# First loads and key weights in three parts, epsilon as a statistics record, in an eight-core attention kernel

## The diff under test

The first group's context half is loaded first and by itself, its x half later. The key weights of all heads come in three loads and three `prep_m` parts: head pairs 0-1, 2-3 and 4-7; the third part uses banks 5 and 7. The first group's kn32 moves from ScalarE to VectorE, the keys take their low times high and high times high passes ahead of high times low, and the three idle matmuls ahead of the first keys go. The epsilon operations go: each statistics tile has a third record with count 0, mean 0 and a sum of squares of D x EPS, which the aggregation adds into the variance, and GpSimd takes the power straight from it. The step counts of the waits drop by one accordingly, and the rest of the PSUM places are renumbered. Behind these first calls, the engines' lists keep their order.

```diff
-CTX_AT = [(2, 0), (7, 1), (7, 5), (7, 8)]
-XF_AT = [(5, 0), (5, 1), (3, 5), (6, 9)]
-M_AT = [((0, 0), (1, 0)), ((3, 0), (4, 0))]
+CTX_AT = [(2, 0), (7, 2), (7, 6), (7, 9)]
+XF_AT = [(5, 1), (5, 2), (3, 5), (6, 9)]
+M_PARTS = [(0, 0, 2), (0, 2, 2), (1, 0, 4)]
+M_AT = [((0, 0), (1, 0)), ((3, 0), (4, 0)), ((5, 0), (7, 0))]
...
+M_BEGINS = [q * HP // 2 + first for q, first, _ in M_PARTS]
...
+        stats = sb("stats", [P, 2 * NT + 3 * NT, 9])
+        z_st = stats[:, 0:2 * NT].rearrange("p (g a j) k -> p g a j k", g=G, a=2)
+        c_st, o_st, d_st = (stats[:, (2 + k) * NT:(3 + k) * NT] for k in range(3))
...
-        def x_epsilon(add, g):
-            add(z_rs[:, g, 0], z_mv[:, g, 0, :, 1], x_steps[g], 4)
-
...
-            def load_kq(q):
-                sp.dma_start(kq_s[:, q], heads_kq[q].rearrange("a p h d -> p a h d")).then_inc(kq_loaded[q], 16)
-
-            load_xc(0)
+            def load_kq(part):
+                q, first, n = M_PARTS[part]
+                heads = slice(first, first + n)
+                sp.dma_start(kq_s[:, q, :, heads], heads_kq[q, :, :, heads].rearrange("a p h d -> p a h d")).then_inc(kq_loaded[part], 16)
+
+            sp.dma_start(xcs[:, 0, 1], xc[0, :, 1]).then_inc(ctx0_loaded, 16)
             load_kq(0)
             sp.dma_start(cols[:], cols_in).then_inc(cols_loaded, 16)
             load_kq(1)
+            sp.dma_start(xcs[:, 0, 0], xc[0, :, 0]).then_inc(xc_loaded[0], 16)
+            load_kq(2)
             load_xc(1)
             sp.dma_start(vf_s, heads_vf.rearrange("a p h d -> p a h d")).then_inc(vf_loaded, 16)
...
-            def prep_m(q, *freed):
-                pe.wait_ge(kq_loaded[q], 16)
+            def prep_m(part, *freed):
+                q, first, n = M_PARTS[part]
+                pe.wait_ge(kq_loaded[part], 16)
                 for par in range(2):
                     if freed[par]:
                         pe.wait_ge(*freed[par])
-                for hp in range(HP // 2):
+                for k in range(n):
                     for par in range(2):
-                        b, _ = M_AT[q][par]
-                        last = mm(bank[b][:, hp * D:(hp + 1) * D], half(kq_s, par)[:, q, 0, hp, :], half(kq_s, par)[:, q, 1, hp, :],
-                                  start=True, stop=True)
-                        if hp == HP // 2 - 1:
+                        b, _ = M_AT[part][par]
+                        last = mm(bank[b][:, k * D:(k + 1) * D], half(kq_s, par)[:, q, 0, first + k, :],
+                                  half(kq_s, par)[:, q, 1, first + k, :], start=True, stop=True)
+                        if k == n - 1:
                             last.then_inc(filled[b], 1)
...
             def keys(g, hp, freed):
 
                 to, done = place(KEYS_AT[g * HP + hp], freed)
-                if hp == 0:
+                if hp == 0 and g:
                     pe.wait_ge(kn_steps[g], 3)
-                if g == 0 and hp % (HP // 2) == 0:
-                    for par in range(2):
-                        pe.wait_ge(m_steps[2 * hp // HP][par], 2)
                 for par in range(2):
                     dst = to[:, par * GT:(par + 1) * GT]
+                    if g == 0 and hp in M_BEGINS:
+                        pe.wait_ge(m_steps[M_BEGINS.index(hp)][par], 2)
+                    if g == 0 and hp == 0 and par == 0:
+                        pe.wait_ge(kn_steps[g], 1)
                     mm(dst, m_lo[:, hp, par, :], kn_hi[:, g, :], start=True, stop=False)
-                    mm(dst, m_hi[:, hp, par, :], kn_lo[:, g, :], start=False, stop=False)
-                    last = mm(dst, m_hi[:, hp, par, :], kn_hi[:, g, :], start=False, stop=True)
+                    mm(dst, m_hi[:, hp, par, :], kn_hi[:, g, :], start=False, stop=False)
+                    if g == 0 and hp == 0 and par == 0:
+                        pe.wait_ge(kn_steps[g], 3)
+                    last = mm(dst, m_hi[:, hp, par, :], kn_lo[:, g, :], start=False, stop=True)
                 last.then_inc(done, 1)
...
-            warm_up(); prep_m(0, None, None); transpose_ctx(0, None); prep_m(1, None, None); project_ctx(0, None)
-            transpose_x(0, None); keep_warm(3, KEYS_AT[0], None); keys(0, 0, None); keys(0, 1, m_out(0, 1))
+            warm_up(); prep_m(0, None, None); transpose_ctx(0, None); prep_m(1, None, None); prep_m(2, None, None)
+            project_ctx(0, m_out(2, 0)); transpose_x(0, None); keys(0, 0, m_out(2, 1)); keys(0, 1, m_out(0, 1))
             keys(0, 2, m_out(0, 0)); keys(0, 3, m_out(1, 1)); keys(0, 4, ctx_out(0)); transpose_ctx(1, k_out(0))
             keys(0, 5, m_out(1, 0)); keys(0, 6, k_out(1)); project_ctx(1, xf_out(0)); transpose_x(1, x_out(0))
...
-            def m_high_half(q, par):
-                from_ = to_read(act, M_AT[q][par])
-                activation(m_hi[:, q * HP // 2:(q + 1) * HP // 2, par, :], by_head(from_), ACT.Copy, scale=SCALE0)\
-                    .then_inc(m_steps[q][par], 1)
+            def m_high_part(part, par):
+                n, at = M_PARTS[part][2], M_BEGINS[part]
+                from_ = to_read(act, M_AT[part][par])
+                activation(m_hi[:, at:at + n, par, :], by_head(from_[:, 0:n * D]), ACT.Copy, scale=SCALE0)\
+                    .then_inc(m_steps[part][par], 1)
...
-                activation(kn32[:, g, :], from_[:, 0:GT], ACT.Identity, bias=col(KB), scale=col(KG)).then_inc(kn_steps[g], 1)
+                if g:
+                    activation(kn32[:, g, :], from_[:, 0:GT], ACT.Identity, bias=col(KB), scale=col(KG)).then_inc(kn_steps[g], 1)
                 activation(kn_hi[:, g, :], from_[:, 0:GT], ACT.Identity, bias=col(KB), scale=col(KG)).then_inc(kn_steps[g], 1)
...
+                if g == 0:
+                    act.wait_ge(kn_steps[g], 2)
                 activation(xk[:, g, :], from_[:, 0:GT], ACT.Identity, bias=col(XB), scale=col(XG)).then_inc(xk_ready[g], 1)
...
-            exp_table(); scale_bias(); m_high_half(0, 1); context_in(0); m_high_half(0, 0); keys_in(0)
-            m_high_half(1, 1); values_in(0); m_high_half(1, 0); keys_out(0, 0); keys_out(0, 1); keys_out(0, 2)
+            exp_table(); scale_bias(); m_high_part(0, 1); m_high_part(0, 0); keys_in(0); m_high_part(1, 1)
+            m_high_part(1, 0); context_in(0); values_in(0); m_high_part(2, 1); m_high_part(2, 0); keys_out(0, 0)
+            keys_out(0, 1); keys_out(0, 2); keys_out(0, 3); context_in(1); keys_in(1); keys_out(0, 5); values_in(1)
...
-            for tile in (idle, xf, fc2t, h4,):
+            nc.vector.memset(idle[:], 0.0).then_inc(zeros_set, 1)
+            nc.vector.memset(stats[:, :, 6:8], 0.0).then_inc(zeros_set, 1)
+            nc.vector.memset(stats[:, :, 8:9], D * EPS).then_inc(zeros_set, 1)
+            for tile in (xf, fc2t, h4):
...
-            def m_low_half(q, par):
-                dve.wait_ge(m_steps[q][par], 1)
-                heads = m_hi[:, q * HP // 2:(q + 1) * HP // 2, par, :]
-                b, _ = M_AT[q][par]
+            def m_low_part(part, par):
+                dve.wait_ge(m_steps[part][par], 1)
+                n, at = M_PARTS[part][2], M_BEGINS[part]
+                b, _ = M_AT[part][par]
                 nc.vector.scalar_tensor_tensor(
-                    out=m_lo[:, q * HP // 2:(q + 1) * HP // 2, par, :], in0=by_head(bank[b]), scalar=SCALE0,
-                    in1=heads.bitcast(F32), op0=ALU.mult, op1=ALU.subtract).then_inc(m_steps[q][par], 1)
+                    out=m_lo[:, at:at + n, par, :], in0=by_head(bank[b][:, 0:n * D]), scalar=SCALE0,
+                    in1=m_hi[:, at:at + n, par, :].bitcast(F32), op0=ALU.mult, op1=ALU.subtract).then_inc(m_steps[part][par], 1)
+
+            def first_keys_in():
+                dve.wait_ge(kn_steps[0], 1)
+                b, _ = CTX_AT[0]
+                nc.vector.tensor_scalar(kn32[:, 0, :], bank[b][:, 0:GT], col(KG), col(KB), ALU.mult, ALU.add).then_inc(kn_steps[0], 1)
...
-                    nc.vector.bn_stats(st[:, j, :], src[:, j, :]).then_inc(steps, 1)
+                    nc.vector.bn_stats(st[:, j, 0:6], src[:, j, :]).then_inc(steps, 1)
...
-            def add_epsilon(rs, variance, steps, done):
-
-                dve.wait_ge(steps, done)
-                nc.vector.tensor_scalar(rs, variance, EPS, None, ALU.add).then_inc(steps, 1)
...
-                dve.wait_ge(xc_loaded[g], 16)
+                dve.wait_ge(xc_loaded[g] if g else ctx0_loaded, 16)
...
-            ctx_statistics(0); x_statistics(0); ctx_aggregate(0); x_aggregate(0); ctx_epsilon(add_epsilon, 0)
-            x_epsilon(add_epsilon, 0); normalise_ctx(dve, 0); bound_values(); m_low_half(0, 1); ctx_statistics(1)
-            m_low_half(0, 0); ctx_aggregate(1); kn_low_half(0); ctx_epsilon(add_epsilon, 1); m_low_half(1, 1)
-            x_statistics(1); vn_low_half(0); x_aggregate(1); m_low_half(1, 0); x_epsilon(add_epsilon, 1); xf_copy(0)
-            queries_out(0); x_statistics(2); ctx_statistics(2); x_aggregate(2); ctx_aggregate(2); normalise_x(dve, 1)
```

(72 more changed lines are left out.)

245 lines of the change are left out of this document (94 added, 151 removed).

## What the kernel has to compute

```python
def block0(q, k, v):                     # x, ctx, ctx; B = 128, T = 64, D = 128, 16 heads of 64
    qn, kn, vn = ln(q), ln(k), ln(v)     # each norm with its own gain and bias, EPS = 1e-5
    qh, kh, vh = (einsum('btd,hed->bhte', z, W) for z, W in ((qn, Wq), (kn, Wk), (vn, Wv)))
    p = softmax((einsum('bhte,bhse->bhts', qh, kh) + rel_bias[idx]) / 8)
    x = q + einsum('bhts,bhse->bthe', p, vh).reshape(B, T, 1024) @ fc_w.T + fc_b
    return x + gelu(ln(x) @ W1.T + b1) @ W2.T + b2

def ln(x):
    m = mean(x); v = mean((x - m) ** 2)
    return (x - m) * rsqrt(v + EPS) * g + b

def block1(ctx, x):                      # small cross attention, gelu MLP of width 4, self attention
    nx, nf = ln(ctx), ln(x)
    cross = gelu(softmax(nf @ nx.T * s) @ nx @ fc1_w.T + fc1_b) @ fc2_w.T + fc2_b
    nc = ln(cross)
    return nf + gamma2 * (cross + gamma1 * softmax(nc @ nc.T * s) @ nc)
```

## The kernel as it stood

| | before |
|---|---|
| time, median of 3 runs | 145.02 us |
| span of the profiled execution (slowest core, core 4) | 143.3 us |
| PE, DVE, ACT, POOL busy | 93%, 81%, 61%, 46% |
| granted clock, tenths, first six slices of 3.6 us | 9 9 6 5 5 9 |
| spans of cores 0, 5, 6, 7 | 138.2, 138.3, 138.4, 139.6 us |
| spans of cores 1, 2, 3, 4 | 143.2, 141.9, 143.2, 143.3 us |
| first key matmul starts, core 0 / 1 / 3 / 4 | 11.57 / 14.86 / 14.60 / 13.92 us |
| second load of key weights landed, core 0 / core 4 | 8.54 / 9.30 us |
| epsilon operations on DVE (L1173), on ACT (L913) | 15, 8 |

### Profiler output for the unedited kernel

How to read it: one execution, slowest core, us unless ns; L and a number is a source line. 1 busy time by engine, 2 the same in 40 slices (tenths; PEclk the granted TensorE clock), 3 DMA queues, 4 the chain that set the end, 5 groups by cost and what they waited for, 6 DMA issues and landing times.

```text
span 143.3 us, 4151 instructions; the slowest of 8 cores (138.2 to 143.3 us)
## 1 busy us (share of the span) xinstructions
PE 133.5 (93%) x1217; PEld 107.5 (75%) x1217; DVE 116.7 (81%) x312; ACT 87.1 (61%) x185; POOL 66.3 (46%) x87
## 2 busy tenths in 40 slices
PE   5499999999999999999999999999999999988890
PEld 5479999974566898675699835869998898767570
DVE  5658746999999989899689499989978677989872
ACT  3067378539479795027381106895548988997950
POOL 2975349940096095023304158350474722665930
PEclk9965599999999999999999999999999999999999
DMA  4899700000000000000000000000000000001003
GB/s 85 231 298 321 253 2 2 2 0 5 0 0 2 5 0 5 0 0 5 0 2 0 7 0 0 0 5 0 5 0 2 5 0 2 0 7 37 0 5 110
DMA packets 2966, 5.02 MB, mean 35 GB/s; under 512 B 381, under 2 KB 1410, under 8 KB 2946
## 3 DMA queue, kind: packets, MB, share of 16 engines
q1 hardware_dynamic: 2946, 4.77, 11.5%
HBM read 4.24 MB, written 0.52 MB: 33 GB/s over the span
## 4 chain that ended last, share of the span: by engine, by line
PE 78%; DVE 6%; issue 6%; DMA 5%; ACT 2%; SPq 1%; DVEq 1%; ACTq 0%
PE bank L663 14%; PE bank L696 10%; PE bank L676 10%; PE bank L646 6%; PE bank L647 6%; PE bank L648 6%; PE bank L686 5%; DMA hid<-in_heads_kq 5%; PE bank L717 4%; PE bank L726 4%; PE bank L583 1%; PE bank L597 1%; PE bank L633 1%; PE bank L573 1%; PE bank L813 1%
## 5 line engine op out<-in xcount | busy, mean ns | idle before, releaser
L646 PE MATMUL bank<-kn_hi,m_lo 128*128 128x256 f32 x64 | 20.1, 314 | 0.2 <-DVE kbuf L1213 0.2
L979 ACT ACTIVATE vbuf<-bank 128x512 f32<-128x512 f32 x20 | 11.9, 597 | 12.5 <-PE bank L663 12.0
L425 POOL TENSOR_TENSOR prob<-prob,b_rcp 128x1024 f32<-128x1024 f32 x6 | 11.3, 1904 | 17.7 <-DVE b_rcp L1248 17.7
L647 PE MATMUL bank<-kn_lo,m_hi 128*128 128x256 f32 x64 | 19.0, 296 | 0.0
L648 PE MATMUL bank<-kn_hi,m_hi 128*128 128x256 f32 x64 | 18.9, 295 | 0.0
L696 PEld LDWEIGHTS bank<-vbuf,probT 128*64 128x64 f32 x256 | 14.1, 137 | 1.7 <-issue 1.7
L971 ACT ACTIVATE kbuf<-bank 128x512 f32<-128x512 f32 x17 | 10.1, 601 | 8.6 <-PE bank L648 8.3
L696 PE MATMUL bank<-vbuf,probT 128*64 128x128 f32 x256 | 15.0, 274 | 0.2 <-DVE probT L1227 0.2
L676 PE MATMUL bank<-kbuf,qn 128*64 128x512 f32 x64 | 14.9, 596 | 0.0
L420 POOL TENSOR_TENSOR prob<-prob,b_mx 128x1024 f32<-128x1024 f32 x5 | 9.5, 1911 | 9.8 <-DVE b_mx L1240 9.8
L646 PEld LDWEIGHTS bank<-kn_hi,m_lo 128*128 128x128 f32 x64 | 13.2, 206 | 0.9 <-issue 0.8
(11 more groups left out here) (181 smaller groups left out, 334.9 us busy)
## 6 DMA issues: line engine op xcount, KB each, us to landing
xcs<-in_xc SPq DMA_DIRECT2D x4, 256.0 KB, 8.8
hid<-in_heads_kq SPq DMA_DIRECT2D x2, 512.0 KB, 6.2
hid<-in_heads_vf SPq DMA_DIRECT2D x1, 1024.0 KB, 10.3
rows<-in_rows SPq DMA_DIRECT2D x1, 512.0 KB, 12.1
ffn<-in_ffn SPq DMA_DIRECT2D x1, 512.0 KB, 12.7
out<-hid SPq DMA_DIRECT2D x3, 128.0 KB, 2.1
out<-hid SPq DMA_DIRECT2D x2, 64.0 KB, 1.7
cols<-in_cols SPq DMA_DIRECT2D x1, 43.0 KB, 5.4
```

The lines of the kernel that those rows point to most:

```text
L425: engine.tensor_tensor(prob[:, t % PROBS], prob[:, t % PROBS], b_rcp[:, t, :].unsqueeze(2).to_broadcast((P, H, SEQ)), ALU.mult).then_inc(s ...
L646: mm(dst, m_lo[:, hp, par, :], kn_hi[:, g, :], start=True, stop=False)
L647: mm(dst, m_hi[:, hp, par, :], kn_lo[:, g, :], start=False, stop=False)
L979: activation(vbuf[:, s % VRING, n * HP // 2:(n + 1) * HP // 2, :], by_head(from_), ACT.Copy).then_inc(v_evac_act, 1)
```

## A guess before measuring

Up to the first keys it took the slow cores as bound by TensorE and, beside it, VectorE's list. 145.0 + 2.4 (later first keys) - 0.8 (shorter norms) = 146.6 us, range 144.9 to 148.0.

## Timing with the edit

New time over old: 1.0205, so slower.

| | before | changed |
|---|---|---|
| time, median of 4 runs | 145.12 us (144.79 to 145.59) | 147.76 us (147.27 to 148.42) |
| ratio, 95% interval | | 1.0205 (1.0152 to 1.0259) |
| span of the profiled execution, slowest core | 143.3 us | 145.8 us (core 5) |
| spans of the 8 cores | 138.2 to 143.3 us | 144.1 to 145.8 us |

The account below looks back on a forecast made before the run.

Parts of the forecast that it names:

- The dependence on part 3: Before the first keys: projection, transposes and keys wait for the third part's low half in bank 5; TensorE idles some 4 us.
- When VectorE comes to the second group's statistics: On VectorE's list before the first keys: these statistics follow their group's load, which lands near 10.2 us.
- The work from there to the last low half: VectorE's list from the second group's statistics to the last low half: 4.8 us, so 15.1 us with some gaps.
- The third load: Key weights of the third part: the same bytes load ahead as before, so they land at about 9.3 us.
- The clock: First key matmuls: half clock on every core, 0.21 us a matmul against 0.12, so nothing comes back there.
- The fast cores lose their lead: End of the span: the cores that ended at 138 us lose their lead, with first keys at half clock everywhere.
- The epsilon record: Norms on the path: 0.2 to 0.3 us less each without epsilon operations, mostly in the last 30 us; 0.8 us in all.

## Afterwards

### Why the prediction was right in its direction and too small in size

The main cause of the slowdown is one dependence: the change puts the third part of the key weights into banks 5 and 7, and hangs the projection, the transposes and the first keys on the copies of that part. TensorE stood still for 3.89 us until VectorE had written the last low half (15.78 us), and the first key came at 17.55 us instead of 14.26. With the third part moved behind the first two key pairs, the banks given to the projection and the keys first and the engines' lists reordered to match, the kernel took 146.38 us where the changed kernel took 148.37 on the same chip: 2.0 us of the 2.4 us lost there. The move of the first keys' float copy to VectorE and the new order of the passes were not tested alone.

The prediction was 146.6 us, 1.6 us more than before: 2.4 us lost up to the first keys, 0.8 us won by the shorter norms. Measured were 147.76 us, 2.6 us more by the medians and 3.0 us by the ratio. The step that failed is the time at which VectorE comes to the second group's statistics, 11.61 us instead of 10.2, and with it the loss of 2.4 us, which measured 3.3 at the first key. The gain of 0.8 us was too large as well.

- **The dependence on part 3: right.** It was forecast that the last low half on VectorE's list would release the projection and the first keys behind it, with TensorE idle for some 4 us; the trace has 3.89 us.
- **When VectorE comes to the second group's statistics: the step that failed.** The prediction took 10.2 us from the profile before, as the landing of that group's load. That row has no wait: the statistics started there right behind a low half (10.13 us), so it shows only that the load had landed by then. In the changed kernel two things came later, and both at the same time. The load landed at 11.52 us. And VectorE's list, with the first keys' float copy, their low half and the five small operations of the values' bound ahead of the statistics, came to them at 11.49 us; the bound alone took from 10.38. The statistics came at 11.61 us, 1.4 us late. Either alone would have held them to within 0.2 us of that. In a second run of the same kernel seven of the eight cores waited for the load, 0.28 to 0.82 us; with the old loads put back VectorE no longer waited for the load, but its list came to the statistics at 12.50 us on the slowest core.
- **The work from there to the last low half: too large.** Forecast 4.9 us, measured 4.2 (11.61 to 15.78). It took back half of that error. From the low half's end to the first key it was 1.77 us, with 1.6 forecast. Together these make the first key 3.3 us later and not 2.4.
- **The third load: too early, and a second way to the same end.** Forecast at 9.3 us; TensorE took it up at 10.07 us on the slowest core. On two cores that were as slow within 0.1 us it landed at 10.56 and 10.61 us, and there its matmuls and copies set the last low half, near 15.8 us too. So the statistics were not the only thing that held these cores: with VectorE's part-3 copies moved ahead, one core had this load at 11.14 us and the time stayed at 147.7 us.
- **The clock: right in kind.** Half clock was forecast for the first keys on every core, and by the pitch of 0.21 us (0.12 at full clock) it came on every core. Eight idle matmuls in the wait put seven of eight cores at full clock and cut the slowdown from 2.05% to 1.17%, with intervals that just overlap. They win back a cost that the slow cores of the kernel before paid too: from the first key to the first scores the slowest core took 17.85 us before and 17.64 us after. So against the kernel before it was the start that cost, as the prediction had it, and the clock only on the four fast cores. The Trainium skill, page "TensorE: Matmul & The Clock Gate", section "HAM oscillation — how this bites in real kernels", describes this pattern: waits between bursts of matmuls cost the engine its clock, so that each burst starts cold. This case agrees on core 2, where the third part's matmuls ran at full clock (16 rows in 1.16 us) and the keys behind a wait of 4.43 us were 0.21 us apart. On the slowest core the engine was at half clock already before the wait (the same 16 rows in 2.08 us).
- **The fast cores lose their lead: right.** Four cores that had ended at 138.2 to 139.6 us ended at 144.1 to 145.8. This costs nothing by itself, since the slowest core sets the time.
- **The epsilon record: right in kind, too large.** Forecast 0.8 us, mostly in the last 30 us. The stretch from the first values to the last result is 0.55 us shorter (102.62 to 102.07 us), 0.43 of it in its last 26 us, and the epsilon record alone, put into the kernel before, gave 144.88 us against 145.39, with an interval that just touches no change (0.9934 to 1.0004).

The sum with measured terms, on the cores that ended last: 3.0 us lost at the first values, 0.55 us won behind them, 2.5 us in the spans (143.3 to 145.8).

### What to carry to other kernels

When a change cuts a preparation into parts, write down for each consumer which part it now waits for, its PSUM bank included: a bank handed on by a late part makes an early consumer late. Count the release time along the new list of the engine that releases it, every small operation included, and not from the time at which the old list did the same step; a row without a wait says only that its load had landed, not when. Where two arrivals come within a few tenths of a microsecond, as the load and the list did here, taking one away wins next to nothing. And when a dependence is taken away, look for what ends second.

### What the hardware showed that was not expected

VectorE took three times as long beside GpSimd, in a place that the change created. GpSimd's memsets now stand behind its first power operation and so meet VectorE's normalisation. Timeline of the changed kernel, core 5:

```profile
5.60 0.94 POOL L1405 MEMSET h<- 5x1024 f32 x1
5.76 1.82 DVE L431 TENSOR_SCALAR cn_tok<-xcs,z_mv,z_rs 128x128 f32<-128x128 f32 x2 [0.97 <-POOL z_rs L1434]
...
6.48 0.94 POOL L1406 MEMSET pbd<- 128x1024 f32 x1
```

The two normalisations took 1.82 us together; in the kernel before, with no memset beside them, 0.60 us (core 4):

```profile
6.56 0.60 DVE L430 TENSOR_SCALAR cn_tok<-xcs,z_mv,z_rs 128x128 f32<-128x128 f32 x2 [0.96 <-POOL z_rs L1443]
```

They end 0.16 us behind the second memset. GpSimd was not slowed: its memsets took 0.94 us each in both kernels. The Trainium skill, page "SBUF — State Buffer", section "SBUF: two separate sides", says that the port pair shared by the two engines is an exclusive lock: where VectorE works in a 2-port mode, or has two SBUF inputs beside a GpSimd operation that reads SBUF, the engine that comes second "fully blocks". The rows agree with such a lock, but no run here shows in which mode the normalisation works, and none moved the memsets to prove the cause. On core 5 it cost little, as TensorE was at the first part's matmuls until 8.0 us; on cores 0, 2, 4 and 6 TensorE waited 0.36 to 1.42 us for the result.

The granted clock in the records was 1.000 on core 5 while its matmuls stood 0.21 us apart, the pitch of 1.2 GHz in this kernel. The Trainium skill, page "TensorE: Matmul & The Clock Gate", section "Seeing it yourself", warns that the clock's trace events have been unreliable; this trace agrees.

Chips differ: the kernel before took 145.39, 149.33 and 145.95 us (medians) on three of them. A kernel measured on one can be set against another only through a kernel run on both.
